# Attention's values and projections as crossed pairs of 64-row tiles, and reciprocals in quarters

## The diff under test

It acts on attention's TensorE program and its partners. The values of a step are no longer two matmuls with 128 rows of contraction but two pairs with 64 rows: first rows 0 to 63 for one head beside rows 64 to 127 for the other, then, crossed, the other half of the rows for each. The step's scores and the projections for the next pair stand between the two. The projections take two jobs at a time in the same manner, in groups of 12 steps of which 11 carry work: first half of the slots, then the crossed half. Each crossing waits on a semaphore for the first half, as both halves add into the same bank. The values of a chunk wait for both copies of psO; VectorE copies both after the chunk's last matmul. A reciprocal of 64x512 becomes four of 64x128 in successive steps. The bias of the exponential is given as a number instead of a tile in SBUF.

```diff
@@ -41,31 +41,30 @@
 
 NQK = NCH + NKC
 NJOB = NQK + 8
-NMM = NQK * NDT + 32 * NDT
-V_COST = 0.32
-JOB_STEPS = 120
-
-
-def mms_through(u):
-
-    cost = (NQK * NDT + 32 * NDT * V_COST) * min(1.0, (u + 1) / JOB_STEPS)
-    if cost < NQK * NDT:
-        return int(cost)
-    return min(NMM, NQK * NDT + int((cost - NQK * NDT) / V_COST + 0.01))
-
-
-def mm_job(m):
-
-    if m < NQK * NDT:
-        return m // NDT, m % NDT
-    m -= NQK * NDT
-    return NQK + m // (4 * NDT), m % (4 * NDT)
-
-
-def jobs_through(u):
-
-    m = mms_through(u)
-    return m // NDT if m < NQK * NDT else NQK + (m - NQK * NDT) // (4 * NDT)
+NGRP = NJOB // 2
+GRP_STEPS, GRP_WORK = 12, 11
+
+
+def group_slots(q):
+
+    return 2 * NDT if 2 * q < NQK else 8 * NDT
+
+
+def slots_at(u):
+
+    q, i = u // GRP_STEPS, u % GRP_STEPS
+    if q >= NGRP or i >= GRP_WORK:
+        return q, range(0)
+    n, f = group_slots(q) // 2, (GRP_WORK + 1) // 2
+    if i < f:
+        return q, range(n * i // f, n * (i + 1) // f)
+    return q, range(n + n * (i - f) // (GRP_WORK - f), n + n * (i + 1 - f) // (GRP_WORK - f))
+
+
+def jobs_at(u):
+
+    q, i = u // GRP_STEPS, u % GRP_STEPS
+    return (2 * q, 2 * q + 1) if q < NGRP and i == GRP_WORK - 1 else ()
 
 
 def oproj_job(T, dh):
...
@@ -251,7 +249,8 @@
         s_wk = [sem(f"wk{i}") for i in range(2)]
         s_wv = [sem(f"wv{i}") for i in range(2)]
         s_proj, s_projE = sem("proj"), sem("projE")
-        s_qk, s_exp, s_pv, s_pvA = sem("qk"), sem("exp"), sem("pv"), sem("pvA")
+        s_qk, s_exp, s_pv = sem("qk"), sem("exp"), sem("pv")
+        s_pvH, s_projH = sem("pvH"), sem("projH")
         s_cpA, s_cpB, s_rec, s_norm = sem("cpA"), sem("cpB"), sem("rec"), sem("norm")
         s_wo, s_bo, s_stg, s_z, s_tab = sem("wo"), sem("bo"), sem("stg"), sem("z"), sem("tab")
         s_xo = [sem(f"xo{i}") for i in range(2)]
...
@@ -580,27 +578,35 @@
             project_first(NKC - 1)
 
 
-            def project(p, m):
-                j, i = mm_job(m)
-                b, pj = p % 2, psP[j % 2]
-                q = NJOB * (p - 1) + j
-                if m == 0:
+            def project(p, q, m):
+                n, b = group_slots(q), p % 2
+                ph, i = 2 * m // n, m % (n // 2)
+                if m == 0 and q == 0:
                     pe.wait_ge(s_wq[b], 16 * (p // 2 + 1))
                     pe.wait_ge(s_wk[b], 16 * (p // 2 + 1))
                     pe.wait_ge(s_wv[b], 16 * (p // 2 + 1))
-                if i == 0 and q >= 2:
-                    pe.wait_ge(s_projE, q - 1)
-                if j < NQK:
-                    w, n = (cqp[b], j) if j < NCH else (ckp[b], j - NCH)
-                    mm = pe.matmul(pj[:], w[:, i, :], xnT[:, i, n * 512:(n + 1) * 512],
-                                   start=(i == 0), stop=(i == NDT - 1))
-                else:
-                    k, dt = i // NDT, i % NDT
-                    kt = 4 * (j - NQK) + k
-                    mm = pe.matmul(pj[:, k * 128:(k + 1) * 128], xnT[:, dt, kt * 128:(kt + 1) * 128],
-                                   cvp[b][:, dt, :], start=(dt == 0), stop=(dt == NDT - 1))
-                if i == (NDT if j < NQK else 4 * NDT) - 1:
-                    mm.then_inc(s_proj, 1)
+                if m == 0 and (p > 1 or q):
+                    pe.wait_ge(s_projE, NJOB * (p - 1) + 2 * q)
+                if m == n // 2:
+                    pe.wait_ge(s_projH, NGRP * (p - 1) + q + 1)
+                for half in ((0, 1), (1, 0))[ph]:
+                    o, j = 64 * half, 2 * q + (half ^ ph)
+                    rows, pj = slice(o, o + 64), psP[half ^ ph]
+                    if j < NQK:
+                        w, t, dt = (cqp[b], j, i) if j < NCH else (ckp[b], j - NCH, i)
+                        mm = pe.matmul(pj[:], w[rows, dt, :], xnT[rows, dt, t * 512:(t + 1) * 512],
+                                       start=(ph == 0 and dt == 0), stop=(ph == 1 and dt == NDT - 1),
+                                       tile_position=(o, 0))
+                    else:
+                        k, dt = i // NDT, i % NDT
+                        kt = 4 * (j - NQK) + k
+                        mm = pe.matmul(pj[:, k * 128:(k + 1) * 128], xnT[rows, dt, kt * 128:(kt + 1) * 128],
+                                       cvp[b][rows, dt, :], start=(ph == 0 and i == 0),
+                                       stop=(ph == 1 and i == n // 2 - 1), tile_position=(o, 0))
+                    if m == n - 1:
+                        mm.then_inc(s_proj, 1)
+                if m == n // 2 - 1:
+                    mm.then_inc(s_projH, 1)
 
             def scores(g):
                 p, u = g // SPP, g % SPP
@@ -620,19 +626,22 @@
                                    start=True, stop=True, tile_position=(64 * h, 0))
                 mm.then_inc(s_qk, 1)
 
-            def values(g):
+            def values(g, second):
                 k, kt, b = g // SPC, g % SPC, (g // SPP) % 2
-                pe.wait_ge(s_exp, g + 1)
-                if kt == 0 and k:
-                    pe.wait_ge(s_cpA, k)
-                mm = pe.matmul(psO[:, 0:512], Vp[b][:, kt, 0:128], PT[:, g % NPT, 0:512],
-                               start=(kt == 0), stop=(kt == SPC - 1))
-                if kt == SPC - 1:
-                    mm.then_inc(s_pvA, 1)
-                if kt == 0 and k:
-                    pe.wait_ge(s_cpB, k)
-                pe.matmul(psO[:, 512:1024], Vp[b][:, kt, 64:192], PT[:, g % NPT, 512:1024],
-                          start=(kt == 0), stop=(kt == SPC - 1)).then_inc(s_pv, 1)
+                if not second:
+                    pe.wait_ge(s_exp, g + 1)
+                    if kt == 0 and k:
+                        pe.wait_ge(s_cpA, k)
+                        pe.wait_ge(s_cpB, k)
+                else:
+                    pe.wait_ge(s_pvH, g + 1)
+                for half in ((1, 0) if second else (0, 1)):
+                    head = (half + second + kt) % 2
+                    rows, o = slice(64 * half, 64 * half + 64), 512 * head
+                    mm = pe.matmul(psO[:, o:o + 512], Vp[b][rows, kt, 64 * head:64 * head + 128],
+                                   PT[rows, g % NPT, o:o + 512], start=(kt == 0 and not second),
+                                   stop=(kt == SPC - 1 and second), tile_position=(64 * half, 0))
+                mm.then_inc(s_pv if second else s_pvH, 1)
 
             def oproj(c, m):
                 T, dh, dt = 4 * c + m // 16, m // 8 % 2, m % 8
@@ -663,22 +672,35 @@
             scores(0)
             scores(1)
             for g in range(NSTEP):
+                p, u = g // SPP, g % SPP
+                q, slots = slots_at(u)
+                first = g % SPC == 1
+                if g and not first:
+                    values(g - 1, False)
                 if g + 2 < NSTEP:
                     scores(g + 2)
+                if first:
+                    if p + 1 < NPAIR:
+                        for m in slots[:-1]:
+                            project(p + 1, q, m)
+                    values(g - 1, False)
+                    if p + 1 < NPAIR:
+                        for m in slots[-1:]:
+                            project(p + 1, q, m)
+                if p + 1 < NPAIR:
+                    for m in (() if first else slots):
+                        project(p + 1, q, m)
                 if g:
-                    values(g - 1)
-                p, u = g // SPP, g % SPP
-                if p + 1 < NPAIR:
-                    for m in range(mms_through(u - 1) if u else 0, mms_through(u)):
-                        project(p + 1, m)
-                else:
+                    values(g - 1, True)
+                if p + 1 == NPAIR:
                     k, at = u // SPC, u % SPC
                     if k >= 2 and at in (8, 10, 12, 13):
                         turn(4 * (k - 2) + (8, 10, 12, 13).index(at))
                     if k >= 1:
                         for m in range(oproj_through(at - 1), oproj_through(at)):
                             oproj(k - 1, m)
-            values(NSTEP - 1)
+            values(NSTEP - 1, False)
+            values(NSTEP - 1, True)
 
 
             def shared_unit(h, i):
@@ -857,7 +879,7 @@
                 act.wait_ge(s_qk, g + 1)
                 if g >= NPT:
                     act.wait_ge(s_pv, g - NPT + 1)
-                act.activation(PT[:, g % NPT, :], psS[g % 2][:], AF.Exp, bias=C_M12,
+                act.activation(PT[:, g % NPT, :], psS[g % 2][:], AF.Exp, bias=-12.0,
                                scale=0.125).then_inc(s_exp, 1)
                 if g >= NSTEP - SPP:
                     k, at = g % SPP // SPC, g % SPC
@@ -938,7 +960,7 @@
 
             def project_out(p, j):
                 b, pj = p % 2, psP[j % 2]
-                dve.wait_ge(s_proj, NJOB * (p - 1) + j + 1)
+                dve.wait_ge(s_proj, NJOB * (p - 1) + j // 2 * 2 + 2)
                 if j < NCH:
                     if j == 0 and p >= 2:
                         dve.wait_ge(s_qk, SPP * (p - 1))
```

(22 more changed lines are left out.)

## What the kernel has to compute

```python
def _L0_attn_ref(x, wq_c, wq_b, wk_c, wk_b, wv_c, wv_b, wo_c, wo_b):
    Q = circulant(x, wq_c, wq_b)      # irfft(rfft(x) * rfft(c)) + b
    K = circulant(x, wk_c, wk_b)
    V = circulant(x, wv_c, wv_b)
    ...                               # reshape to (bs, seq_len, 16, 64)
    attn_logits = jnp.einsum('bqhd,bkhd->bhqk', Q, K) * scale
    attn_weights = jax.nn.softmax(attn_logits, axis=-1)
    out_heads = jnp.einsum('bhqk,bkhd->bqhd', attn_weights, V)
    return circulant(out_heads.reshape(bs, seq_len, dm), wo_c, wo_b)
...
x = x + _L0_attn_ref(_layernorm(x, axis=-1), ...)
x = x + _L0_ffn_ref(_layernorm(x, axis=-1), ...)   # top 2 of 8 experts of width 1408, shared MLP of width 2816
```

## The kernel as it stood

| what | before |
|---|---|
| measured time, median of 3 (lowest to highest) | 2579.54 us (2577.46 to 2671.21) |
| profiled execution: its time, span of its slowest core | 2576.22 us, 2574.6 us |
| spans of the eight cores | 2548.9 to 2574.6 us |
| busy: TensorE, its weight loads, ScalarE, VectorE | 2434.0, 1225.9, 1368.4, 789.5 us |
| the 1024 exponentials (L860): busy, idle before them, of that until the scores came | 1113.0, 93.9, 84.4 us |
| the 64 reciprocals (L972): busy, mean | 214.2 us, 3347 ns |
| granted clock of TensorE, 250 to 1290 us | 1.00 |
| TensorE busy in 250 to 500, 500 to 750, 750 to 1000 us | 246.7, 246.9, 247.2 us |

### One profiled run, no edit

The page is one execution under the profiler, slowest core; times in us unless marked ns, Lnnn a source line. Parts: engine busy times, 40 slices in busy tenths (PEclk is TensorE's granted clock), DMA queues, the critical chain, the costliest instruction groups (busy, mean ns, idle before and its releaser), DMA issues.

```text
span 2574.6 us, 41127 instructions; the slowest of 8 cores (2548.9 to 2574.6 us)
## 1 busy us (share of the span) xinstructions
PE 2434.0 (95%) x15237; PEld 1225.9 (48%) x15237; DVE 789.5 (31%) x991; ACT 1368.4 (53%) x1466; POOL 225.9 (9%) x250
## 2 busy tenths in 40 slices
PE   5799999999999999999999898899999999997799
PEld 3424243343424333342344344677777777763344
DVE  5523323332333233333564110111111111113331
ACT  5699999999999999999742100111111111111110
POOL 1000000010000100003111400010001010002200
PEclk8899999999999999999999999899999999998899
DMA  7491996739995798015238927999999999958841
GB/s 224 92 111 18 165 171 72 76 40 110 108 114 61 83 110 92 1 34 123 82 100 154 213 75 230 310 331 328 322 331 319 328 325 327 325 150 198 186 129 58
DMA packets 90942, 426.58 MB, mean 166 GB/s; under 512 B 7408, under 2 KB 7424, under 8 KB 78592
## 3 DMA queue, kind: packets, MB, share of 16 engines
q0 software_dynamic: 52688, 329.04, 60.5%
q1 hardware_dynamic: 38064, 94.91, 11.1%
HBM read 482.66 MB, written 122.68 MB: 235 GB/s over the span
## 4 chain that ended last, share of the span: by engine, by line
PE 86%; DMA 8%; DVE 2%; issue 2%; ACT 1%; POOL 0%; SPq 0%; DVEq 0%; ACTq 0%; POOLq 0%
PE psS L617 12%; PE psO L628 12%; PE psD L763 9%; PE psGU L746 9%; PE psO L634 8%; PE psGU L739 8%; PE psP L595 6%; PE psD L715 6%; PE psP L600 4%; PE psGU L700 4%; PE psGU L693 3%; DMA gA<-ysd,sloti 3%; PE psX L648 2%; DMA x1a<-x1s 2%; PE psP L558 1%
## 5 line engine op out<-in xcount | busy, mean ns | idle before, releaser
L860 ACT ACTIVATE PT<-psS,consts 128x1024 bf16<-128x1024 f32 x1024 | 1113.0, 1118 | 93.9 <-PE psS L617 84.4
L872 ACT ACTIVATE gs_sb<-psGU 128x512 bf16<-128x512 f32 x226 | 130.1, 576 | 757.8 <-PE psGU L739 425.4
L617 PE MATMUL psS<-QTp,KTp 64*128 64x512 bf16 x2048 | 400.0, 386 | 10.2 <-ACT PT L860 2.4
L628 PE MATMUL psO<-PT,Vp 128*128 128x512 bf16 x1024 | 399.0, 390 | 6.9 <-DVE osb L962 6.0
L634 PE MATMUL psO<-PT,Vp 128*128 128x512 bf16 x1024 | 388.3, 379 | 6.6 <-DVE osb L964 6.6
L746 PE MATMUL psGU<-xsT,wuR 128*128 128x256 bf16 x2024 | 246.3, 274 | 14.3 <-DVE prodR L1024 14.3
L1024 DVE TENSOR_TENSOR prodR<-psGU,gs_sb 128x512 bf16<-128x512 f32 x138 | 89.2, 647 | 553.9 <-PE psGU L746 553.9
L617 PEld LDWEIGHTS psS<-QTp,KTp 64*128 64x128 bf16 x2048 | 101.1, 93 | 320.3 <-issue 279.5
L739 PE MATMUL psGU<-xsT,wgR 128*128 128x256 bf16 x2024 | 245.3, 274 | 6.1 <-DMA wuR<-wub,widx 6.1
L763 PE MATMUL psD<-wdR,prodR 128*128 128x512 bf16 x1012 | 222.1, 379 | 3.0 <-DVE prodR L1024 1.0
L746 PEld LDWEIGHTS psGU<-xsT,wuR 128*128 128x128 bf16 x2024 | 199.2, 98 | 38.9 <-issue 14.6
(11 more groups left out here) (149 smaller groups left out, 1547.8 us busy)
## 6 DMA issues: line engine op xcount, KB each, us to landing
wgb<-wg POOLq DMA_DIRECT2D x8, 2816.0 KB, 42.3
wub<-wu POOLq DMA_DIRECT2D x8, 2816.0 KB, 69.0
wdb<-wd POOLq DMA_DIRECT2D x8, 2816.0 KB, 93.7
wS<-sgu POOLq DMA_DIRECT2D x22, 1024.0 KB
xst<-xf SPq DMA_DIRECT2D x32, 512.0 KB, 7.3
xsd<-zt SPq DMA_DIRECT2D x1, 11776.0 KB, 125.0
xsN<-xsd SPq DMA_DIRECT2D x23, 512.0 KB
ysd<-yb SPq DMA_DIRECT2D x46, 256.0 KB, 14.7
```

Source lines behind the costliest of these rows:

```text
L617: mm = pe.matmul(psS[g % 2][:, h * 512:(h + 1) * 512], KTp[b][rows, kt * 128:(kt + 1) * 128], QTp[b][rows, c * 512:(c + 1) * 512], start=T ...
L628: mm = pe.matmul(psO[:, 0:512], Vp[b][:, kt, 0:128], PT[:, g % NPT, 0:512], start=(kt == 0), stop=(kt == SPC - 1))
L860: act.activation(PT[:, g % NPT, :], psS[g % 2][:], AF.Exp, bias=C_M12, scale=0.125).then_inc(s_exp, 1)
```

## Timing with the edit

The edit saved 2.3% of the run time.

The changed kernel took 2520.64 us (median of 5) against 2580.32 us: a ratio of 0.9765, 95% interval 0.9746 to 0.9784, 2.35% faster. Two of the five executions after the change, at a granted clock of 0.81 to 0.84 on one die, took 2795.94 and 2837.96 us and are left out of the ratio. In the profiled executions the slowest core's span went from 2574.6 to 2513.7 us, the mean of the eight cores from 2563.7 to 2501.6 us.

A forecast was written before the change was run, and what follows sets the result against it. The prediction took ScalarE's exponentials to bound attention, at about 1.095 us a step. Most of its 54.4 us of waiting should go, with 8 to 15 us kept: 2579.5 - 42 = about 2538 us, range 2514 to 2595.

The forecast's parts named there:

- The step on what bounds attention: Attention's 1024 steps: ScalarE sets the pace while TensorE keeps up, so no step is shorter than about 1.095 us.
- The step on what can be won: Head pairs 0 to 6: ScalarE's 54.4 us of waiting for scores is all the change can win.
- The step on ScalarE's work: Attention's exponentials: the change leaves their work as it was.
- The steps on TensorE's rate: Attention's projection steps: a crossed pair costs one full matmul; query or key steps take 0.96 us, value-projection steps about 1.09.
- The rival that would have made the kernel much slower: Value-projection slots: half loads don't run together, 0.19 instead of 0.096 us, about 2710 us; slower by over 2% given 0.11.
- the ends of chunks: Chunk boundaries, both psO copies before the first value pair: 8 to 15 us kept, together with the projection groups' ends.
- the groups of projections: Ends of the projection groups: share the 8 to 15 us kept with the chunk boundaries.
- the last head pair: Last head pair of attention: still switches tiles for the output projection, so it stays as it was.
- that step, that they are off the path: Attention's quartered reciprocals: not on the path.

## Looking back

### Why the time ended inside the forecast range, and which steps behind it failed

**The main cause.** Attention's steps were paced by TensorE, and it lost about 0.1 us at each change between matmuls on 64 rows and matmuls on 128 rows, twice in each step: 0.32 us instead of 0.21 to 0.22 between starts. With the scores, the values and the projections all in pairs of 64 rows these changes are gone from seven of the eight head pairs. Call a slot one projection matmul on 128 rows, or the pair on 64 rows that does the same work. From scores to scores a step with one query or key slot fell from 1.08 to 0.86 us, one with two from 1.29 to 1.08 us, one with five value slots from 1.14 to 0.93 us: 0.21 us each, which is two changes. A head pair without other disturbance fell from 148.3 to 131.4 us. That it is the changes of mode and not the crossing is shown by crossing the values alone: with the projections back on 128 rows both delays of 0.31 to 0.32 us return, the same steps take 1.08, 1.29 and 1.14 us again, a head pair takes 151.1 us, and the kernel takes 2604.26 us, 1.0104 of the time before (0.9995 to 1.0214). The Trainium skill, TensorEngine Tiling (Array Packing), Tiling Modes, says that a change of tiling mode, not of the tile alone, drains the engine; the traces agree, with about 0.1 us for each.

**The step on what bounds attention failed.** The forecast took ScalarE as the pace, with a floor of 1.095 us a step read from two exponentials that ran in 2.19 us. A run of exponentials overlaps, and two that are merged in a row of the timeline need not have been as close as they can be: the closest steps before the change, those at the end of a head pair without projections, stood 0.997 us apart. Against that floor the steps with query and key projections took 1.18 us and those with value projections 1.12 us from scores to scores on average, so TensorE had 0.12 to 0.18 us to win in each. The direct proof: with only the exponential shortened by 90 ns, which is 92 us over 1024 of them, attention became 8.5 us shorter and the kernel took 2570.45 us.

**The step on what can be won failed with it.** The forecast held ScalarE's 54.4 us of waiting during seven head pairs to be all there was to win. Idle time between instructions leaves out the slack inside a chain of overlapping ones. The attention of the changed kernel is 59.6 us shorter while ScalarE's idle time before exponentials went up, from 93.9 to 158.5 us.

**The step on ScalarE's work was wrong.** The forecast said that the exponentials' work stays as it was. The bias as a number instead of a tile in SBUF took each from 1114 to 1024 ns, and the closest distance from 0.997 to 0.904 us. With the pairs but the tile as bias the kernel took 2541.08 us, close to the 2538 us forecast; with both 2520.64 us. The number is worth 8.1 us of attention alone and 20.5 us behind the pairs (1162.7 to 1142.2 us, means of the eight cores): the floor matters once TensorE has come down to it. The Trainium skill, ScalarE: Activation LUTs, What ACT_TABLE_LOAD costs, states about 93 ns for each pointer operand of an ACTIVATE; the traces agree with 90 ns. It also states an overlap of about 93 ns between successive ones; here it is 1114 - 997 = 117 ns with the tile and 1024 - 904 = 120 ns with the number, and the measurement decides.

**The steps on TensorE's rate: one held, one was mis-sized.** A crossed pair costs what one full matmul costs, 0.21 to 0.22 us. The steps with query and key projections were forecast at 0.96 us and took 0.96 us on average. Those with value projections were forecast at 1.09 us and took 0.97 us. The forecast read 0.096 us for a slot from a row in which five loads of weights span 0.48 us, but that is how long one load lasts, and the loads overlap: the matmuls of these slots stood 0.056 us apart before the change and after it, so that the step comes to 3 x 0.215 + 5.8 x 0.056 = 0.97 us. The rival that would have made the kernel much slower, half loads that cost 0.19 us for two, did not arise: two half loads and their two short matmuls go by every 0.056 us.

**The terms left out or too small.** To see where the time of a head pair goes, take for each step the median of the steps with equally many projection slots. These add up to 146.3 us of the 148.3 us before and to 121.3 us of the 131.4 us after, 25.0 us less, or 175 us over seven pairs. Attention shows 59.6 of them on core 2. The others went back in four places:

- 53 us to gaps of TensorE of 2 to 4 us, all of them on core 2 in the value projections, and to what follows them, of which the forecast said nothing. There TensorE waits for its own instructions: each of the 13 gaps of core 2, 41.5 us together, ends 0.9 to 1.6 us after a block of 16 KB has landed in its instruction queue. A head pair now has 3360 loads, matmuls and semaphore waits on TensorE instead of 2016, so the blocks are used up faster than they come while another queue's conversion of the experts' weights fills the DMA engines. The profile counts 171 blocks instead of 132. In these stretches the granted clock also fell to 0.5 (1.2 GHz), seven times on core 2, for 27.3 us in all; before the change it stayed at 1.00 there. With the conversions moved out of attention the gaps were gone, the clock stayed at 1.00, and attention took 1092.8 us instead of 1145.7. How the 53 us divide between the gaps and the lower clock was not measured. The Trainium skill, Runtime: NRT & Kernel Launch, Instruction fetch mechanics, describes the refill in blocks of 16 KB over a DMA queue of the sequencer's own, and calls its cost mostly hidden; by the trace the blocks are of that size, and their cost is hidden only while the engines are free or the blocks are needed rarely enough.
- 33 us to the ends of chunks: 6.9 instead of 2.2 us of a head pair over the medians, over seven pairs. Crossing lets both heads finish together in the last matmul pair, so both copies, 1.3 us, now stand between one chunk and the next, where the copy of one head could run under the other's matmul. With the crossed value pair moved ahead of the projections in a chunk's last step a pair without gaps fell from 131.4 to 130.2 us.
- 24 us to the groups of projections: 3.2 us of a head pair where it was nothing before, nearly all in the first step of each group, 0.4 to 0.5 us over the median. TensorE waits there for VectorE's copies, in one such step 0.35 us. Two projections are now made at once, in both banks of psP, and the next two cannot start before both are copied. The forecast kept 8 to 15 us for this and the chunks' ends together; they took 57 us.
- 4.7 us to the last head pair, forecast to stay: 167.1 to 171.8 us. It still changes to 128 rows for the output projection. Between its crossed pairs stand only the scores, and the second one starts 0.32 us after them. This term and the one before it are read from the traces; no run varied either alone.

175 less 53, 33, 24 and 4.7 is 60, the measured 59.6 us. So the forecast of 2538 us and the measured 2520.64 us are near each other by luck: a floor read too high, and with it too small a gain, nearly offset losses that were not seen. The forecast gain was 42 us and the measured one 59.7 us, 2.35%, where the forecast gave 0.27 to more than 2% and 0.62 to less. The whole reciprocals of before gave 2515.16 us in the changed kernel, not to be told from it; that step, that they are off the path, held.

### What to carry to other kernels

Read an engine's floor from the closest distance between starts that the trace has anywhere, not from durations or idle time, and compare it with the distance in the steps at stake; only the difference tells who sets the pace. If matmuls on 64 rows stand in a loop with matmuls on 128 rows, bring all of them to one mode or none: crossing the values alone lengthened attention by 24 us here where the whole shortened it by 63 us (means of the eight cores). A change that adds many short instructions to an engine should be looked at beside the DMA traffic of the same stretch, since its instructions come over the same engines. Two outputs that are made at once also have to be copied out at once, and the engine waits for both copies. A bias that is a constant should be a number.

### What the runs showed of the hardware

- A tile of one number for each partition as the bias of a 128x1024 exponential costs 90 ns: 1114 against 1024 ns.
- Two changes between 64-row and 128-row tiles in a step cost about 0.1 us each, whichever of the two comes first: 0.31 to 0.32 us between starts instead of 0.21 to 0.22.
- Loads of weights overlap: one of 128x128 lasts 0.096 us, yet loads and matmuls of 128 columns went by every 0.056 us, and so did pairs of 64x128 loads with two matmuls.
- Blocks of instructions of 16 KB reached TensorE every 10 to 11 us while software DMA had 99.6% of the 16 engines, and every 5 to 8 us, without a gap, where it had 25.6%. Before the change the steps with value projections took one every 10 to 17 us and had no gap. These are the distances of the packets of the instruction queue in the two traces; what holds a block up in the DMA engines, whether the depth of the other queue or the order of service, no run tells apart.
- In stretches with gaps of 2 to 4 us TensorE's granted clock fell to 0.5 for 3.4 to 6.9 us at a time on core 2 (27.3 us in all); four value matmuls then took 1.09 instead of 0.61 us.
- Head pairs without such gaps repeat (131.4 or 131.5 us for pair 6 on all eight cores), those with gaps scatter by some us (146.0 to 152.5 us for pair 3).
